# VectorE takes over the rounding of the value tiles from GpSimd, at steps 9 and 12 of each chunk

## The chip, the cores and the metric

The kernel runs on one core of one Trainium2 chip. The metric is the device time of one execution in microseconds; a measurement of this kernel can tell about 0.2% from no change. Five engines work side by side: PE (TensorE), DVE (VectorE), ACT (ScalarE), POOL (GpSimd) and SP, which issues the loads. They meet only at semaphores.

## The reference, cut to what matters

Two transformer layers over 896 tokens of 256 values, with a context of 24,000 keys. Nearly all of the time is the first cross-attention (16 heads of 16 columns). For this change one thing matters: the values `v` are quantised for each column, so that the kernel needs whole numbers `round(v / s)`, and multiplies them with the attention weights, which are themselves quantised to 255 levels.

```python
def _fq_sym(x, axis):
    s = jnp.max(jnp.abs(x), axis=axis, keepdims=True) / 127.0
    q = jnp.clip(jnp.round(x / s), -127.0, 127.0) * s
...
v = _fq_sym(v, axis=2)
attn = jnp.einsum('bhqd,bhkd->bhqk', q, k)
attn = _fq_unsigned(jax.nn.softmax(attn), axis=-1)
out = jnp.einsum('bhqk,bhkd->bhqd', attn, v)
```

## The kernel before

The attention stage's exponentials run from 736 to 4,254 us of the 4,694. The stage walks through 16 heads, each head in 8 chunks of 3,000 keys, each chunk in 24 **steps** of 125 keys: 3,072 steps. While head h is attended to, the row maxima of head h+1 are searched, so that each step has work of both.

In one step each engine does this, in the order in which its program is written:

- **PE**: the scores of the step's 125 keys with 896 queries (two matmuls, L1320); beside them two **pieces** of the next head's scores (L1348, sometimes three to a step, 48 to a chunk), each into one of three PSUM banks; then the sums of earlier steps (L1366 with the rounded weights, L1374 with the exact ones). The sums of steps i-5 and i-4 are begun at an odd step i, and need `r` of both. At steps 14, 16 and 18 it also adds up the whole values of the **next** chunk's `vt` tile (L1425), ahead of that step's scores; before the first of these it waits for `vt_ready` to reach 2.
- **ACT**: the exponentials `e` of the step (L1596, 125 x 896).
- **POOL**: the rounded weights `r` of the step from `e` (L1815, 125 x 896). After steps 1 and 4 it multiplies one half of the next chunk's values `vr` by `v_inv` (`scaled_values`, L316, 125 x 192 each), after steps 7 and 10 it rounds one half of them into `vt` (`whole_values`, L322, 125 x 192 each, f32 to f16) and adds one to `vt_ready`. In the last chunk of a head it makes the next head's shift after step 13 (`turn_shift`, L1802 to L1810).
- **DVE**: for each piece one maximum over a PSUM bank (L1630, 428, 432 or 500 columns), which frees that bank for the third piece after it (`s1_free`). It waits for each piece at L1627. In this stage it does nearly nothing else, the last head apart, where there are no pieces and it makes half of `r` (L1664).

In the last head (`shared` in POOL's program) nothing changes. SP loads the next values into `vr` when `vr_free` is given, which stands behind the second half's rounding.

`pool_done` and `dve_done` make the engine wait until its own instruction has written. Each wait and each `sem_inc` that stands by itself is an instruction of its own in the engine's queue.

Of the kernel before, what the change touches and what calls it, by code (L numbers as in the profile page):

```python
# [54 lines left out]
ROUND = 12582912.0  # L55
# [8 lines left out]
def build(nc, t):  # L64
    f32, bf16, f16 = mybir.dt.float32, mybir.dt.bfloat16, mybir.dt.float16
    ALU, ACT, AX = mybir.AluOpType, mybir.ActivationFunctionType, mybir.AxisListType
    pe, act, dve, pool, sp = nc.tensor, nc.scalar, nc.vector, nc.gpsimd, nc.sync
# [4 lines left out]
    def semaphore(name):  # L72

        return stages[-1].enter_context(nc.semaphore(name))
# [9 lines left out]
    def two(name):  # L84
        return [semaphore(f"{name}{u}") for u in range(2)]

    def sbuf(st, name, shape, dt=f32):
        return st.enter_context(nc.sbuf_tensor(name, shape, dt))
# [9 lines left out]
    def dve_done(ins):  # L98

        ins.then_inc(dve_wrote, 1)  # L100
        dve.wait_ge(dve_wrote, 1).then_inc(dve_wrote, -1)

    def pool_done(ins):
        ins.then_inc(pool_wrote, 1)
        pool.wait_ge(pool_wrote, 1).then_inc(pool_wrote, -1)  # L105
# [20 lines left out]
    def halves_of(w):  # L126
# [23 lines left out]
    vr = sbuf(key_st, "vr", [KT, CT, HDIM])  # L150
# [6 lines left out]
    shift_parts = sbuf(key_st, "shift_parts", [QB, NQB, SROWS], bf16)  # L157
    decay = sbuf(key_st, "decay", [P, 1])
    vr_ld, vr_free, vt_ready = semaphore("vr_ld"), semaphore("vr_free"), semaphore("vt_ready")
    k1_ld, k1_free, k2_ld, k2_free, sk_ld, q1_ld, q1_free, q2_ld, q2_free = (  # L160
        two(n) for n in ("k1_ld", "k1_free", "k2_ld", "k2_free", "sk_ld", "q1_ld", "q1_free", "q2_ld", "q2_free"))
    shift_ready, shift_turned, q2_ready = (semaphore(n) for n in ("shift_ready", "shift_turned", "q2_ready"))
# [84 lines left out]
    VTILES = CT // 2  # L247
# [63 lines left out]
    def scaled_values(h, half):  # L311

        if half == 0:
            pool.wait_ge(vr_ld, 16).then_inc(vr_ld, -16)  # L314
        part = vr[:, half * VTILES:(half + 1) * VTILES, :]
        pool_done(pool.tensor_tensor(part, part,  # L316
                                     v_inv[:, bass.ds(h * HDIM, HDIM)].rearrange("p (o d) -> p o d", o=1)
                                     .to_broadcast([KT, VTILES, HDIM]), ALU.mult))

    def whole_values(x, half):  # L320
        tiles = slice(half * VTILES, (half + 1) * VTILES)
# [758 lines left out]
    STEPS = NCH * CT  # L1080
    MAIN = STEPS - len(EARLY)
    SCALED, WHOLE, CHAINED = (1, 4), (SLOTS - 1, SLOTS + 2), 13
    WEIGHED = (0, 4, 8, 12)
    SUMMED, SUMMED_FIRST = (14, 16, 18), (1, 2, 3)
    VTILES_SUMMED = CT // len(SUMMED)

    def attention():
        st = ExitStack()
        vt = [vt0, sbuf(st, "vt1", [KT, CT, HDIM], f16)]
# [34 lines left out]
        v_free, cb_ld, cb_free = (two(n) for n in ("v_free", "cb_ld", "cb_free"))  # L1124
# [70 lines left out]
        def over_chunks(chunk):  # L1195

            for j in range(NCH):
                chunk(j, j % 2, j == 0, j == NCH - 1)
# [422 lines left out]
        def dve_program():  # L1621
# [17 lines left out]
            def copy_shifts(half, y, pair):  # L1639
                lo, hi = ((0, BANK), (BANK, TOK))[half]  # L1640
                ps = turn.next()
                dve.wait_ge(shift_turned, 1).then_inc(shift_turned, -1)
                if pair:
                    rows = slice(ROWS1, ROWS1 + SROWS)
                    dve_done(dve.tensor_copy(q1[1 - y][rows, lo:hi], ps[rows, 0:hi - lo]))
                copied = dve.tensor_copy(q2[y][0:SROWS, lo:hi], ps[0:SROWS, 0:hi - lo])
                if half == 0:
                    copied.then_inc(s1_free, 1)
                else:
                    dve_done(copied)  # L1650
                    dve.sem_inc(s1_free, 1)
                    dve.sem_inc(q2_ready, 1)
# [96 lines left out]
            def head(h1, h2, finished, y, more):  # L1749
                first, second = h1 is not None, h2 is not None  # L1750

                def chunk(j, u, head_start, last):
                    if not first and head_start:
                        weights()
                    for i in range(CT):
                        step = j * CT + i
                        todo = pieces(step, finished is not None, more) if first else []
                        if not first and i % 2 == 1:
                            rounded(j, i)
                        if not first and i in WEIGHED:  # L1760
                            weigh_context(j * 2 + WEIGHED.index(i) // NC, WEIGHED.index(i) % NC)
                        if not first:
                            kept_sums(j, i)
                        if first and step == MAIN:
                            dve.tensor_reduce(run_max[:, :], maxima[y][:, :, :], axis=AX.X, op=ALU.max).then_inc(max_ready, 1)
                        if first and step - MAIN in SHIFTED:
                            copy_shifts(SHIFTED.index(step - MAIN), y, not more)
                        for ahead, n in todo:
                            piece(n, 1 - y if ahead else y)

                over_chunks(chunk)
# [26 lines left out]
        def pool_program():  # L1798
            def turn_shift(h1):

                pool.wait_ge(max_ready, 1).then_inc(max_ready, -1)
                pool_done(pool.tensor_tensor(shift[:, :], run_max[:, :],  # L1802
                                             sq[:, :, bass.ds(h1, 1)].rearrange("p b o -> p (b o)"), ALU.mult))
                pool_done(pool.tensor_scalar(shift[:, :], shift[:, :], -1.0, LOG255, ALU.mult, ALU.add))
                for part in range(2):
                    pool_done(pool.tensor_copy(shift_parts[:, :, part], shift[:, :]))
                    rest = shift[:, :] if part == 0 else shift_parts[:, :, 2]
                    pool_done(pool.tensor_tensor(rest, shift[:, :], shift_parts[:, :, part], ALU.subtract))
                pool_done(pool.tensor_copy(shift_parts[:, :, 3:5], shift_parts[:, :, 0:2]))
                pool.tensor_copy(shift_parts[:, :, 5], shift_parts[:, :, 0]).then_inc(shift_ready, 1)  # L1810

            def rounded(n, i):
                step = n * CT + i
                pool.wait_ge(e_wrote[step // STEPS % 2], step % STEPS + 1)
                pool.tensor_scalar(r[i % SLOTS][:, :, :], e[i % SLOTS][0:KT, :, :], 1.0, HALFWORD, ALU.mult, ALU.add)\  # L1815
                    .then_inc(r_ready, 1)

            def chunk(n, u, h, shared):

                for i in range(CT):  # L1820
                    if not shared or i % 2 == 0:
                        rounded(n, i)
                    if n % NCH == NCH - 1 and i == CHAINED and n // NCH < HEADS - 1:
                        turn_shift(n // NCH + 1)
                    if h is not None and i in SCALED:
                        scaled_values(h, SCALED.index(i))
                    if h is not None and i in WHOLE:
                        if i == WHOLE[0]:
                            pool.wait_ge(v_free[1 - u], 1).then_inc(v_free[1 - u], -1)
                        whole_values(vt[1 - u], WHOLE.index(i))  # L1830

            pool.sem_inc(v_free[1], 1)
            pool_done(pool.memset(zeros[:, :], 0.0))
            for u in range(2):
                pool_done(pool.memset(zt[u][:, :, :], 0.0))
                pool_done(pool.memset(zt[u][:, :, HDIM:], 1.0))
                pool_done(pool.affine_select(out=zt[u][:, :, HDIM:], in_=zt[u][:, :, HDIM:], compare_op=ALU.is_ge,
                                             fill=0.0, base=KT - 1, pattern=[[0, CT]], channel_multiplier=-1))
            pool.sem_inc(ones_ready, 1)
            pool_done(pool.memset(one[:, :], 1.0))  # L1840
            pool_done(pool.memset(head_sel[:, :], 1.0))
            pool_done(pool.affine_select(out=head_sel[:, :], in_=head_sel[:, :], compare_op=ALU.is_ge, fill=0.0,
                                         base=0, pattern=[[1, DIM]], channel_multiplier=-HDIM))
            pool_done(pool.affine_select(out=head_sel[:, :], in_=head_sel[:, :], compare_op=ALU.is_ge, fill=0.0,
                                         base=HDIM - 1, pattern=[[-1, DIM]], channel_multiplier=HDIM))
            for n in range(1, HEADS * NCH + 1):
                chunk(n - 1, (n - 1) % 2, n // NCH if n < HEADS * NCH else None, n > (HEADS - 1) * NCH)
            pool.wait_ge(vr_free, 1).then_inc(vr_free, -1)
# [607 lines left out]
```

## Time and profile before

| | |
|---|---|
| timed runs | 4693.1, 4701.27 and 4703.33 us, median 4701.27 us |
| span of the profiled execution | 4694.3 us (no time of its own is given beside it; the median is 7.0 us above the span) |
| busy, share of the span | PE 96%, DVE 86%, POOL 79%, ACT 77% |
| TensorE's granted clock | 0.9 or more of full speed in nearly every slice of the span, 1.00 in the windows of the attention stage below |
| DMA | 57 GB/s over the span, about 34 GB/s in the attention stage |

A busy share is an average over the span. In the attention stage PE, DVE, ACT and POOL are all busy for nine tenths or more, so the share does not say who waits for whom; the order of events inside a chunk does.

### The profile page before, as it was taken

The numbers are of one execution on the slowest core, as the hardware profiler recorded it, in microseconds if no ns is written. First come the engines' busy times: TensorE is split into PE (matmuls) and PEld (weight loads), VectorE is DVE, ScalarE is ACT, GpSimd is POOL, SyncE is SP. The second block draws the span as 40 slices with busy tenths as digits, with TensorE's granted clock in tenths as the row PEclk, the third lists the DMA queues.
The fourth block names the chain that finished last, engine by engine and source line by source line (L and its number), as shares of the span: only waits on it lengthen the run. The fifth ranks groups of instructions, "written<-read, shape, count | busy, mean of one in ns | idle before, by whom it ended". The sixth has DMA issues, their size and how long they took to land. (4 is left out here: it accounts for less than half of the span.)

```text
span 4694.3 us, 152400 instructions
## 1 busy us (share of the span) xinstructions
PE 4491.6 (96%) x54943; PEld 2034.4 (43%) x54943; DVE 4053.7 (86%) x7370; ACT 3591.9 (77%) x4027; POOL 3701.5 (79%) x4040
## 2 busy tenths in 40 slices
PE   7999998999999999999999999999999999888999
PEld 5666663333333333333333333333333333334655
DVE  6778888999999999999999999999999999774333
ACT  3555557889989898999898988989899989873121
POOL 5777777899999999999999999999999999762000
PEclk9999998999999999999999999999999999988999
DMA  3455542111111111111111111111111111442000
GB/s 100 152 160 168 166 148 57 35 33 34 33 35 31 36 34 33 34 33 33 35 32 35 32 35 34 33 35 32 36 33 34 33 33 32 142 153 90 0 38 8
DMA packets 222780, 268.90 MB, mean 57 GB/s; under 512 B 34366, under 2 KB 202809, under 8 KB 221289
## 3 DMA queue, kind: packets, MB, share of 16 engines
q1 hardware_dynamic: 167529, 203.57, 15.2%
q10 hardware_dynamic: 54528, 55.60, 3.7%
q8 instruction: 464, 7.60, 0.7%
q14 instruction: 259, 2.12, 0.1%
HBM read 174.57 MB, written 82.97 MB: 55 GB/s over the span
## 5 line engine op out<-in xcount | busy, mean ns | idle before, releaser
L1596 ACT ACTIVATE e_home<-ps_scores,sk 125x896 f32<-125x896 f32 x3072 | 3033.2, 1007 | 274.9 <-ACTq L1590 136.0
L1630 DVE TENSOR_REDUCE unit_max<-ps_maxima 128x1 f32<-128x428 f32 (+2 forms) x5760 | 3135.9, 607 | 88.8 <-DVEq L1627 72.5
L1815 POOL TENSOR_SCALAR r<-e_home 125x896 f32<-125x896 f32 x2976 | 2771.1, 950 | 337.7 <-ACT e_home L1596 143.8
L1374 PE MATMUL ps_maxima<-e_home,zt 126*17 126x224 f32 x24576 | 1712.1, 354 | 9.6 <-PEq L1358 7.3
L1348 PE MATMUL ps_maxima<-k_home,q 48*128 48x428 bf16 (+2 forms) x5760 | 1596.9, 350 | 12.1 <-PEq L1347 0.5
L1320 PE MATMUL ps_scores<-q,k_home 54*128 54x448 bf16 x5760 | 1589.2, 355 | 5.3 <-PEq L1505 2.9
L1366 PE MATMUL ps_maxima<-r,vt 125*16 125x224 f16 x12288 | 855.5, 268 | 39.2 <-PEq L1360 21.0
L1320 PEld LDWEIGHTS ps_scores<-q,k_home 54*128 54x128 bf16 x5760 | 329.3, 95 | 950.5 <-issue 765.9
L1374 PEld LDWEIGHTS ps_maxima<-e_home,zt 126*17 126x17 f32 x24576 | 628.7, 96 | 17.1 <-issue 15.2
L1366 PEld LDWEIGHTS ps_maxima<-r,vt 125*16 125x16 f16 x12288 | 297.7, 85 | 766.2 <-issue 764.2
L1348 PEld LDWEIGHTS ps_maxima<-k_home,q 48*128 48x128 bf16 x5760 | 527.2, 93 | 197.6 <-issue 51.1
L2029 ACT ACTIVATE gate<-ps_maxima 128x448 f32<-128x448 f32 x74 | 40.2, 543 | 318.5 <-ACTq L2028 318.5
L689 DVE TENSOR_REDUCE unit_max<-ps_q 128x1 f32<-128x500 f32 x322 | 211.1, 669 | 79.2 <-DVEq L688 78.1
L1966 PE MATMUL ps_maxima<-hT,gu_w 128*128 128x448 f32 (+1 forms) x592 | 254.6, 555 | 8.1 <-PEq L2003 8.1
L517 PE MATMUL ps_k<-e_home 128*125 128x256 f32 x768 | 253.6, 413 | 0.0
L517 PE MATMUL ps_v<-e_home 128*125 128x256 f32 x768 | 234.1, 387 | 0.0
L322 POOL TENSOR_SCALAR vt<-vr 125x192 f16<-125x192 f32 x256 | 224.9, 879 | 0.4 <-POOLq L105 0.4
L942 ACT ACTIVATE krows<-ps_q 128x1000 bf16<-128x1000 bf16 x192 | 184.0, 1006 | 50.0 <-ACTq L941 49.9
L2040 DVE TENSOR_TENSOR weighted<-ps_maxima,gate 128x448 f32<-128x448 f32 x70 | 43.7, 624 | 194.2 <-DVEq L2039 194.1
L1594 ACT ACTIVATE zt<-ps_scores 32x128 f32<-32x128 f32 x384 | 103.8, 270 | 107.2 <-ACTq L1590 98.2
L316 POOL TENSOR_TENSOR vr<-vr,v_inv 125x192 f32<-125x192 f32 x256 | 159.6, 624 | 10.5 <-POOLq L314 10.2
L517 PEld LDWEIGHTS ps_v<-e_home 128*125 128x125 f32 x768 | 147.6, 192 | 23.1
(278 smaller groups left out, 2976.8 us busy)
## 6 DMA issues: line engine op xcount, KB each, us to landing
k_rows<-krows ACTq DMA_DIRECT2D x48, 1000.0 KB, 6.8
k_home<-k_rows SPq DMA_DIRECT2D x408, 93.8 KB
k_home<-k_rows SPq DMA_DIRECT2D x120, 281.2 KB
e_home<-in_ctxT SPq DMA_DIRECT2D x48, 500.0 KB, 4.0
vr<-v_raw SPq DMA_DIRECT2D x128, 187.5 KB
cb<-in_ctxT SPq DMA_DIRECT2D x16, 1500.0 KB, 6.0
v_raw<-e_home SPq DMA_DIRECT2D x12, 1000.0 KB
v_raw<-vb SPq DMA_DIRECT2D x12, 1000.0 KB
```

The costliest lines, as they stand in the source:

```text
L322: pool_done(pool.tensor_scalar(x[:, tiles, :], vr[:, tiles, :], ROUND, ROUND, ALU.add, ALU.subtract))
L517: last = [pe.matmul(ps[:, i, :], cx[u][:, c, tile], wkv[:, c, lo:lo + DIM], start=(c == 0 and lo > 0), stop=(c == NC - 1)) for ps, lo in h ...
L689: top = dve.tensor_reduce(unit_max[:, b, n:n + 1], first_bank(n, b)[:, 0:GK], axis=AX.X, op=ALU.max)
L942: copied = act.activation(rows[u][:, :, i * KT:(i + 1) * KT], pst[copied_turns.next()][:, :, 0:KT], ACT.Copy)
L1320: made = pe.matmul(score_banks(i)[:, g, :], k2[u][:, i * KT:i * KT + P], q2[y][:, g * HALF:(g + 1) * HALF], start=True, stop=True, tile_po ...
L1348: pe.matmul(ps[:, 0:hi - lo], q1[y][rows, b * QB:(b + 1) * QB], k1[u][rows, lo:hi], start=True, stop=True, tile_position=(ROWS1, 0)).then_ ...
L1366: made = pe.matmul(psav[c:c + HDIM, lo:hi], vt[u][:, i + s, :], words[:, g, 2 * lo:2 * hi:2], start=False, stop=False, skip_group_check=Tr ...
L1374: made = pe.matmul(psav[c:c + WIDE, lo:hi], zt[u][0:ONES_ROW + 1, i + s, :], e[(i + s) % SLOTS][0:ONES_ROW + 1, g, lo:hi], start=head_firs ...
L1596: act.activation(e[i % SLOTS][0:KT, :, :], score_banks(i)[0:KT, :, :], ACT.Exp, scale=sk[u][:, i:i + 1]).then_inc(e_wrote[h % 2], 1)
L1630: top = dve.tensor_reduce(maxima[y][:, b, slot:slot + 1], ps[:, 0:hi - lo], axis=AX.X, op=ALU.max)
L1815: pool.tensor_scalar(r[i % SLOTS][:, :, :], e[i % SLOTS][0:KT, :, :], 1.0, HALFWORD, ALU.mult, ALU.add)\
L1966: last = pe.matmul(ps[0:n, 0:HALF], ffn.gu_w[:, x, at:at + n], hT[:, c, g * HALF:(g + 1) * HALF], start=(c == 0), stop=(c == NC - 1))
```

## The change

The two roundings of 125 x 192 leave POOL's steps 7 and 10 and go to DVE's steps 9 and 12, ahead of the pieces of those steps, in the 120 chunks that have pieces. POOL gives `v_scaled` after each of its two multiplications, and DVE waits for it. DVE also takes over the wait for the free `vt` tile and the increments of `vt_ready` and `vr_free`.

```diff
+    def round_values(x, half):
+        tiles = slice(half * VTILES, (half + 1) * VTILES)
+        dve.wait_ge(v_scaled, 1).then_inc(v_scaled, -1)
+        rounded = dve.tensor_scalar(x[:, tiles, :], vr[:, tiles, :], ROUND, ROUND, ALU.add, ALU.subtract)
+        if half == 0:
+            rounded.then_inc(vt_ready, 1)
+        else:
+            dve_done(rounded)
+            dve.sem_inc(vt_ready, 1)
+            dve.sem_inc(vr_free, 1)
...
+    ROUNDED = (9, 12)
...
+                        if first and i in ROUNDED:
+                            if i == ROUNDED[0]:
+                                dve.wait_ge(v_free[1 - u], 1).then_inc(v_free[1 - u], -1)
+                            round_values(vt[1 - u], ROUNDED.index(i))
                         for ahead, n in todo:
                             piece(n, 1 - y if ahead else y)
...
                     if h is not None and i in SCALED:
                         scaled_values(h, SCALED.index(i))
-                    if h is not None and i in WHOLE:
+                        if not shared:
+                            pool.sem_inc(v_scaled, 1)
+                    if h is not None and i in WHOLE and shared:
```

On DVE the first searched head's first chunks were one unbroken row of maxima:

```order
L1630 TENSOR_REDUCE unit_max<-ps_maxima 128x1 [waits s1_ready] x384
L1765 TENSOR_REDUCE run_max<-unit_max 128x7 [waits dve_wrote]
L1630 TENSOR_REDUCE unit_max<-ps_maxima 128x1 [waits s1_ready] x15
L1646 CAST q_1<-ps_maxima 6x512 [waits shift_turned]
L1630 TENSOR_REDUCE unit_max<-ps_maxima 128x1 [waits s1_ready] x3
```

Now the same place in DVE's queue begins like this (line numbers are those of the changed kernel, L325 is the rounding):

```order
L1644 TENSOR_REDUCE unit_max<-ps_maxima 128x1 [waits s1_ready] x20
L325 TENSOR_SCALAR vt<-vr 125x192 [waits v_free1,v_scaled]
L1644 TENSOR_REDUCE unit_max<-ps_maxima 128x1 [waits s1_ready] x6
L325 TENSOR_SCALAR vt<-vr 125x192 [waits v_scaled]
L1644 TENSOR_REDUCE unit_max<-ps_maxima 128x1 [waits dve_wrote,s1_ready]
L1644 TENSOR_REDUCE unit_max<-ps_maxima 128x1 [waits s1_ready] x44
```

The maxima behind the second rounding wait for `dve_wrote`, that is, for the rounding's own write. On POOL one chunk stood like this before, from the first multiplication to the end of the chunk:

```order
L316 TENSOR_TENSOR vr<-vr,v_inv 125x192 [waits vr_ld]
L1815 TENSOR_SCALAR r<-e_home 125x896 [waits pool_wrote,e_wrote0]
L1815 TENSOR_SCALAR r<-e_home 125x896 [waits e_wrote0] x2
L316 TENSOR_TENSOR vr<-vr,v_inv 125x192
L1815 TENSOR_SCALAR r<-e_home 125x896 [waits pool_wrote,e_wrote0]
L1815 TENSOR_SCALAR r<-e_home 125x896 [waits e_wrote0] x2
L322 TENSOR_SCALAR vt<-vr 125x192 [waits v_free0]
L1815 TENSOR_SCALAR r<-e_home 125x896 [waits pool_wrote,e_wrote0]
L1815 TENSOR_SCALAR r<-e_home 125x896 [waits e_wrote0] x2
L322 TENSOR_SCALAR vt<-vr 125x192
L1815 TENSOR_SCALAR r<-e_home 125x896 [waits pool_wrote,e_wrote0]
L1815 TENSOR_SCALAR r<-e_home 125x896 [waits e_wrote0] x14
```

And so it stands now:

```order
L317 TENSOR_TENSOR vr<-vr,v_inv 125x192 [waits vr_ld]
L1833 TENSOR_SCALAR r<-e_home 125x896 [waits pool_wrote,e_wrote0]
L1833 TENSOR_SCALAR r<-e_home 125x896 [waits e_wrote0] x2
L317 TENSOR_TENSOR vr<-vr,v_inv 125x192
L1833 TENSOR_SCALAR r<-e_home 125x896 [waits pool_wrote,e_wrote0]
L1833 TENSOR_SCALAR r<-e_home 125x896 [waits e_wrote0] x20
```

Two instructions a chunk have left POOL's queue, and the twenty rounded weights behind the second multiplication follow one another without a break.

## Rows read from the trace of the kernel before

**Rows 1.** The page's engines: busy us (share of the span) xinstructions.
```profile
PE 4491.6 (96%) x54943; PEld 2034.4 (43%) x54943; DVE 4053.7 (86%) x7370; ACT 3591.9 (77%) x4027; POOL 3701.5 (79%) x4040
```
**Rows 2.** The page's costliest groups: xcount, busy us, mean ns of one, idle before.
```profile
L1630 DVE TENSOR_REDUCE unit_max<-ps_maxima 128x1 f32<-128x428 f32 (+2 forms) x5760 | 3135.9, 607 | 88.8 <-DVEq L1627 72.5
...
L322 POOL TENSOR_SCALAR vt<-vr 125x192 f16<-125x192 f32 x256 | 224.9, 879 | 0.4 <-POOLq L105 0.4
```
**Rows 3.** PE in order of time, a chunk's steps 8, 9, 13, 14: start us, us.
```profile
2093.37 0.36 PE L1320 MATMUL ps_scores<-q,k_home 54*128 54x448 bf16 x1
...
2094.44 0.36 PE L1320 MATMUL ps_scores<-q,k_home 54*128 54x448 bf16 x1
...
2098.74 0.36 PE L1320 MATMUL ps_scores<-q,k_home 54*128 54x448 bf16 x1
...
2100.46 0.22 PE L1425 MATMUL ps_scores<-vt,less 125*32 125x64 f16 x2 [0.56 <-ACT e_home L1596]
2100.61 0.36 PE L1320 MATMUL ps_scores<-q,k_home 54*128 54x448 bf16 x1
```
**Rows 4.** POOL in order of time, the same chunk, from r of step 5 on.
```profile
2092.79 2.74 POOL L1815 TENSOR_SCALAR r<-e_home 125x896 f32<-125x896 f32 x3 [0.20 <-POOLq L105]
2095.49 0.86 POOL L322 TENSOR_SCALAR vt<-vr 125x192 f16<-125x192 f32 x1
2096.62 2.74 POOL L1815 TENSOR_SCALAR r<-e_home 125x896 f32<-125x896 f32 x3 [0.27 <-POOLq L105]
2099.33 0.85 POOL L322 TENSOR_SCALAR vt<-vr 125x192 f16<-125x192 f32 x1
```
**Rows 5.** Windows from score 13 to score 14, eight chunks of one head: their sum.
```profile
sum 13.97, PE 10.58 PEld 4.35 DVE 13.18 ACT 11.82 POOL 11.16; mean PE 1.32 PEld 0.54 DVE 1.65 ACT 1.48 POOL 1.39
```
**Rows 6.** The same windows in a head that comes four heads later.
```profile
sum 13.48, PE 10.52 PEld 4.28 DVE 13.07 ACT 11.76 POOL 10.67; mean PE 1.31 PEld 0.54 DVE 1.63 ACT 1.47 POOL 1.33
```
**Rows 7.** PE in order of time, steps 19 and 20 of a head's last chunk.
```profile
2268.03 0.36 PE L1320 MATMUL ps_scores<-q,k_home 54*128 54x448 bf16 x1
...
2269.97 0.28 PE L1366 MATMUL ps_maxima<-r,vt 125*16 125x224 f16 x4 [1.40 <-PEq L1360]
...
2270.78 0.36 PE L1320 MATMUL ps_scores<-q,k_home 54*128 54x448 bf16 x1
```
**Rows 8.** POOL in the same chunk, the next head's shift behind r of step 13.
```profile
2265.13 0.21 POOL L1802 TENSOR_TENSOR shift<-run_max,sq 128x7 f32<-128x7 f32 x1
...
2267.99 3.64 POOL L1815 TENSOR_SCALAR r<-e_home 125x896 f32<-125x896 f32 x4
```
**Rows 9.** PE, two scores of another chunk with three pieces between them.
```profile
2124.39 0.36 PE L1320 MATMUL ps_scores<-q,k_home 54*128 54x448 bf16 x1
...
2125.95 0.36 PE L1320 MATMUL ps_scores<-q,k_home 54*128 54x448 bf16 x1
```
**Rows 10.** DVE in order of time, the two maxima of step 8 of rows 3.
```profile
2093.89 1.11 DVE L1630 TENSOR_REDUCE unit_max<-ps_maxima 128x1 f32<-128x428 f32 x2
```
**Rows 11.** Windows from score 9 to POOL's first rounding, L1815 alone, eight chunks.
```profile
2068.23:2068.76 0.53, 0.53 (x1) 1.00 0.00 0
...
sum 7.71, POOL 7.71; mean POOL 0.96
```
**Rows 12.** DVE in order of time, SBUF to SBUF: key stage, then last head.
```profile
101.96 0.41 DVE L675 TENSOR_SCALAR kparts<-k_scaled 125x512 bf16<-125x512 f32 x1
...
4100.23 0.80 DVE L1664 TENSOR_SCALAR r<-e_home 125x896 f32<-125x896 f32 x1 [0.47 <-ACT e_home L1596]
4102.45 0.63 DVE L1664 TENSOR_SCALAR r<-e_home 125x896 f32<-125x896 f32 x1 [1.42 <-ACT e_home L1596]
```
**Rows 13.** POOL in order of time, the last head, beside those.
```profile
4099.38 1.17 POOL L1815 TENSOR_SCALAR r<-e_home 125x896 f32<-125x896 f32 x1 [0.43 <-ACT e_home L1596]
4101.60 0.94 POOL L1815 TENSOR_SCALAR r<-e_home 125x896 f32<-125x896 f32 x1 [1.04 <-ACT e_home L1596]
```
**Rows 14.** DVE behind a maximum with a wait and three increments.
```profile
2042.40 0.56 DVE L1765 TENSOR_REDUCE run_max<-unit_max 128x7 f32<-128x392 f32 x1 [0.42 <-DVEq L101]
```

More of the change, by code:

```diff
@@ L159, in build @@
     vr_ld, vr_free, vt_ready = semaphore("vr_ld"), semaphore("vr_free"), semaphore("vt_ready")
+    v_scaled = semaphore("v_scaled")
     k1_ld, k1_free, k2_ld, k2_free, sk_ld, q1_ld, q1_free, q2_ld, q2_free = (
```

## The prediction

> **What bounds the kernel now.** The page's engines come first [rows 1]: PE 96%, DVE 86%, POOL 79%. That says only that no engine has much room. The groups come second [rows 2]: DVE spends 3136 us on 5760 maxima of 0.61 us each, and POOL 225 us on the roundings that the change moves, 0.88 us each. What a rounding costs or gives is not its own length, though, but what waits for it; so the third view is the order of events in one chunk.
>
> PE's steps are 1.07 us long where nothing holds them (2093.37 to 2094.44), but from score 13 to score 14 it is 1.87 us [rows 3]. PE then runs L1425 at 2100.46, which needs both halves of `vt`. POOL's second rounding begins at 2099.33 and ends at 2100.18 [rows 4]; its wait and its increment of `vt_ready` fill the time up to there. So the row's releaser (an exponential) is only the last that the profile could name; it is `vt_ready` that PE waits for. POOL is late because the roundings stand among the rounded weights. Over the eight chunks of a head the stretch from score 13 to score 14 sums to 13.97 us [rows 5], in another head to 13.48 us [rows 6], against 8 x 1.07 = 8.56: **5.41 and 4.92 us are lost in a head, 5.17 on average**.
>
> In a head's last chunk there is a second loss. Step 19 lasts 2.75 us (2268.03 to 2270.78), with PE idle for 1.40 us ahead of L1366 [rows 7]. It needs `r` of step 15. POOL starts the shift at 2265.13 and the weights of step 14 at 2267.99, four in 3.64 us, thus 0.90 apart [rows 8]; `r` of step 15 ends at 2267.99 + 0.90 + 0.94 = 2269.83, and PE goes on at 2269.97. That is 2.75 - 1.07 = **1.68 us a head**.
>
> How closely DVE is tied to PE: a chunk step with a third piece lasts 2125.95 - 2124.39 = 1.56 us, 0.49 more than 1.07 [rows 9]. Two maxima back to back take 1.11 us where one takes 0.59, so they start 0.52 apart and overlap by 0.08 [rows 10]. An added 0.52 us of DVE thus costs PE 0.49: a piece needs the bank that the third maximum before it frees, and there is hardly slack. I take for added DVE work W a cost of W - 0.05 (0.03 from this pair, the rest for the short gap that DVE has between two steps).
>
> **The change, part by part, for one head of eight chunks.**
>
> *Taken from POOL.* After step 5 it makes weights without a break, 0.90 apart against steps of 1.07, so it catches up. `vt_ready` comes from DVE at step 12, over a step ahead of PE's need. Gain 5.17. In the last chunk `r` of step 13 would end 2.71 us after score 13: that is where `r` of step 7 stands when POOL is not late, 0.53 + 0.04 behind score 9 [rows 11], two steps after score 7. The shift and the weights of 14 and 15 take 2.86 + 0.90 + 0.94, to 7.4 us after score 13. Step 19's sums come 1.07 + 0.60 (the second rounding's cost, below) + 5 x 1.07 + 0.48 = 7.5 us after it. So that wait goes too, by little: gain 1.68. Sum 6.85 us.
>
> *First rounding, DVE's step 9.* No row shows a 125 x 192 one on DVE. SBUF to SBUF, a 512-element one takes 0.41 and an 896-element one 0.63 [rows 12]; the line through both gives 0.23 at 192. Below it is bounded by nothing, above by 0.41. But these instructions also wait for POOL. At 4100.23 DVE took 0.80, not 0.63: POOL's instruction beside it ran until 4099.38 + 1.17 = 4100.55, 0.32 longer. At 4102.45 POOL's had 0.09 left (to 4102.54), and DVE took its 0.63 [rows 12, 13]. So it takes R + 0.48 where POOL has R left, that is, its own length with 0.15 overlapped. For 192 elements: R + 0.08, at least 0.23.
>
> R in this change: DVE is free at 2093.89 + 1.11 - 0.08 = 2094.92 [rows 10], 0.48 after score 9 (2094.44 [rows 3]). POOL is then in `r` of step 7, 2.74 us after 2092.79, to 2095.53, which is 0.04 behind the start of its next instruction [rows 4]. The windows from score 9 to that start are 0.53 us in the head's first chunk and (7.71 - 0.53)/7 = 1.03 on average in the others [rows 11]: R = 0.09 and 1.03 + 0.04 - 0.48 = 0.59. The two new increments of `v_scaled` make POOL later still: behind a wait alone it stood idle for 0.20 us, behind a wait and one increment for 0.27 [rows 4], so 2 x 0.07 = 0.14. R = 0.23 and 0.73; the rounding takes 0.31 and 0.81, adds W = 0.23 and 0.73 (0.08 overlapped by the next maximum) and costs 0.18 and 0.68. Sum 0.18 + 7 x 0.68 = 4.94. The waits for `v_free` and `v_scaled` are free: both are given some steps before.
>
> The Trainium skill, "SBUF — State Buffer", section "Who interferes with whom", says that whoever takes the port pair shared by VectorE and GpSimd first keeps it for its whole instruction and the other fully blocks. Read strictly it would give R + 0.23 here, not R + 0.08: 7 x 0.15 us a head more, 16 us in all, 4761 us. I go by the row.
>
> *Second rounding, step 12.* PE has been delayed at step 9, so POOL has caught up: `r` of step 10 ends (2.71 after score 10, of which the delay of 0.68 has to be taken) at about 2.71 - 2.14 - 0.68 = -0.1 from score 12, and `r` of step 11 starts 2.71 - 0.94 = 1.77 after score 11, 0.70 after score 12. DVE comes at 0.48, between the two: 0.23 us and no wait. But `dve_done` stands behind it, with two increments and the next piece's wait. Such a row exists: behind a maximum with its own wait and three increments DVE stood idle for 0.42 us [rows 14], as many instructions as here. W = 0.23 + 0.42 = 0.65, cost 0.60, 4.80 in eight chunks. Increment and wait for `vr_free` go over to DVE about as early as before; the load of 187.5 KB that it releases is wanted a chunk later and stays hidden. PE's, ACT's and SP's programs stay as they are.
>
> *Sum.* 4.94 + 4.80 - 6.85 = +2.89 us a head, x 15 heads = **+43 us**. Against the profile's own span that is 4694.3 + 43 = 4737; its median run is 7.0 above the span, so 4745 us.
>
> The Trainium skill, "VectorE: DVE Perf Modes", section "The DRAIN you can't avoid", has it that a semaphore after each instruction costs nothing extra. The 0.42 us [rows 14] speaks against that here; what it would give is the third rival.
>
> **The rivals.**
> - *The second rounding waits for POOL too.* If PE is delayed less than I say, or POOL's weights fall otherwise, it meets on average half of 0.94 us: it takes 0.47 + 0.08 = 0.55, 0.32 more, x 120 = 38 us: **4783**. For it: POOL is busy in most of each step. Against: the gap worked out above.
> - *The first rounding finds POOL idle.* Then it costs 0.23 - 0.08 - 0.05 = 0.10, not 0.68: 4.1 us a head less, **4683**, faster than before. It is decided at R below 0.15, and the windows say 0.59 in seven chunks of eight.
> - *The wait and increments behind the second rounding lie under other work.* It then adds 0.23 - 0.08 and costs 0.10 instead of 0.60: 60 us less, **4685**. For it: a single wait ahead of each maximum is hidden today. Against: the 0.42 us. (It is what the rule just named, of the Trainium skill's "VectorE: DVE Perf Modes", amounts to here.)
> - *PE does not feel DVE at all*, since three banks lie between them: only the gain remains, 15 x 6.85 = 103 us, **4598**. The step with three pieces speaks against it.
> - *Gain and cost cancel*, both read a few tenths wrong: 4692 to 4711. It needs 0.36 us a chunk in all.
>
> **How the numbers follow.** My forecast (4720 to 4770 by itself: each rounding 0.1 us cheaper or dearer is 24 us) has 55%, the second rounding's wait 13%, cancelling 15%, the idle POOL 6%, the free queue 8%, no effect on PE 3%. The range runs from 4700 to 4795: it holds the forecast, its dearer neighbour and most of cancelling, and leaves out the cases below. Slower by over 0.2% (which is about what can be told from no change): 0.70. Within: 0.13. Faster: 0.17.
>
> **What would show it.** Right: score 13 to score 14 no longer waits for `vt_ready` but for a piece's bank; step 19 of a head's last chunk shrinks to about 1.1 us; the first rounding on DVE takes about 0.8 us in seven chunks of eight and 0.3 in one, the second 0.23 followed by 0.4 idle; steps 10 and 13 get longer by about 0.7 and 0.6 us. Wrong: roundings that all take 0.25 us, or steps 10 and 13 of 1.07 us. The weakest numbers are R, which moves with POOL's lateness, and the cost W - 0.05.

## The result and the profile after

| | before | after |
|---|---|---|
| median of the timed runs | 4699.77 us (4693.1 to 4703.33, 4 runs) | 4775.28 us (4769.4 to 4782.01, 4 runs) |
| span of the profiled execution | 4694.3 us | 4770.9 us |

The ratio is 1.0161, interval 1.0147 to 1.0176: the kernel became slower by 75.5 us. The forecast was 4745 us and slower. (The median before is that of four runs; three of them are those given ahead of the prediction.)

The page's engines of the changed kernel, which answer to [rows 1]:

```profile
PE 4542.9 (95%) x54943; PEld 2038.2 (43%) x54943; DVE 4145.2 (87%) x7610; ACT 3595.1 (75%) x4027; POOL 3526.0 (74%) x3800
```

DVE gained 240 instructions and 91.5 us of busy time, POOL lost 240 and 175.5 us. By busy time alone the change looks like a fair trade with an engine that still has 13% to spare. PE's waits tell more. The groups by line for PE, first the pieces of the changed kernel, then those of the kernel before (count, busy us, mean ns, idle us ahead of them and what ended it):

```profile
L1362 PE MATMUL ps_maxima<-k_home,q 48*128 48x428 bf16 (+2 forms) x5760 | 1627.7, 350 | 92.7 <-PEq L1361 78.8
```

```profile
L1348 PE MATMUL ps_maxima<-k_home,q 48*128 48x428 bf16 (+2 forms) x5760 | 1596.9, 350 | 12.1 <-PEq L1347 0.5
```

PE now stands idle for 93 us ahead of the pieces, 79 of them at the wait for a free bank (L1361), where it stood for 12. The chunk of [rows 3] in order of time shows how. PE of the changed kernel (start us, us; in brackets the idle time before it):

```profile
2130.87 0.36 PE L1334 MATMUL ps_scores<-q,k_home 54*128 54x448 bf16 x1
...
2131.95 0.36 PE L1334 MATMUL ps_scores<-q,k_home 54*128 54x448 bf16 x1
...
2132.91 0.34 PE L1362 MATMUL ps_maxima<-k_home,q 48*128 48x432 bf16 x1 [0.41 <-PEq L1361]
...
2133.77 0.36 PE L1334 MATMUL ps_scores<-q,k_home 54*128 54x448 bf16 x1
...
2135.94 0.36 PE L1334 MATMUL ps_scores<-q,k_home 54*128 54x448 bf16 x1
...
2136.78 0.37 PE L1362 MATMUL ps_maxima<-k_home,q 48*128 48x500 bf16 x1 [0.29 <-PEq L1361]
...
2137.57 0.22 PE L1439 MATMUL ps_scores<-vt,less 125*32 125x64 f16 x2
2137.72 0.36 PE L1334 MATMUL ps_scores<-q,k_home 54*128 54x448 bf16 x1
```

The first two rows are scores 9 and 10, 1.08 us apart. Score 11 comes 1.82 us behind score 10, with PE idle at the bank wait at 2132.91. From score 13 (2135.94) to score 14 (2137.72) it is 1.78 us, nearly the 1.87 of [rows 3], for another reason. Before, PE was idle ahead of the sum over the next values (L1425); here its counterpart, L1439, has no idle time and the piece ahead of it has. DVE and POOL of the changed kernel in the same stretch:

```profile
2130.32 1.12 DVE L1644 TENSOR_REDUCE unit_max<-ps_maxima 128x1 f32<-128x428 f32 x2
2131.35 0.92 DVE L325 TENSOR_SCALAR vt<-vr 125x192 f16<-125x192 f32 x1
2132.18 3.23 DVE L1644 TENSOR_REDUCE unit_max<-ps_maxima 128x1 f32<-128x428 f32 x6
2135.33 0.24 DVE L325 TENSOR_SCALAR vt<-vr 125x192 f16<-125x192 f32 x1
2136.02 3.33 DVE L1644 TENSOR_REDUCE unit_max<-ps_maxima 128x1 f32<-128x432 f32 x6 [0.44 <-DVEq L1641]
```

```profile
2130.30 4.56 POOL L1833 TENSOR_SCALAR r<-e_home 125x896 f32<-125x896 f32 x5
2135.54 0.94 POOL L1833 TENSOR_SCALAR r<-e_home 125x896 f32<-125x896 f32 x1 [0.68 <-ACT e_home L1610]
```

The first rounding takes 0.92 us for 0.25 us of work: it starts at 2131.35 and ends at 2132.27, 0.13 behind the POOL instruction in which it started (the second of the five, 0.90 apart: 2130.30 + 0.90 + 0.94 = 2132.14). The second falls into a gap of POOL's, 2134.86 to 2135.54, and takes 0.24. Behind it DVE idles for 0.44 us at the wait in L1641 (the next piece's), with its own wait and two increments ahead of it in the queue. From the start of the rounding to the next maximum it is 0.83 and 0.69 us, and of that PE loses 1.82 - 1.07 = 0.75 one step later and, against the 1.18 us that this step takes without a wait (e3 below), 0.60. All roundings of the changed kernel by line (ns: least, median, most):

```profile
L325 DVE TENSOR_SCALAR vt<-vr x240: 244/278/994, 752.2 to 4092.8; 125x192 f16<-125x192 f32 x120
```

Across the 120 chunks the first roundings have medians of 0.25 us in a head's first chunk and 0.79 to 0.91 us in the other seven. Of the second, 112 take under 0.3 us. The forecast had 0.31, 0.81 and 0.23.

To see what each step of a chunk gained or lost, I took the starts of all 2,880 steps of the attention stage (the first of each step's two score matmuls) from each trace. The table sums, over the 120 chunks, how much longer a step was than in the kernel before, in us; it covers the experiments too. "13 + 14" holds the effect of the second rounding, which in a head's last chunk is felt one step later.

| kernel | step 10 | 13 + 14 | 19 | all 24 steps |
|---|---|---|---|---|
| changed kernel | +68.4 | +27.8 | -19.8 | +81.2 |
| e3_no_rounding | 0.0 | -53.9 | -20.1 | -70.6 |
| e1_first_only | +60.4 | -55.6 | -19.3 | -10.9 |
| e2_second_only | -0.4 | +58.2 | -19.5 | +43.5 |
| e4_no_own_wait | +66.1 | -41.9 | -20.0 | +5.6 |
| e5_no_port | +25.9 | -43.6 | -20.1 | -35.6 |
| e6_at_12_13 | +1.4 | +10.5 | -20.0 | -4.9 |
| e7_one_at_12 | +1.9 | -29.3 | -19.4 | -41.2 |
| e8_one_less | +66.4 | +13.2 | -20.5 | +63.8 |
| e9_one_at_13 | +1.4 | -12.9 | -19.9 | -30.5 |

The three columns hold nearly all of it. What is left (4.8 us in the changed kernel) is mostly step 16, where a handful of the 120 chunks have a single stall of 0.3 to 1.8 us. The last head, which the change leaves alone, moved by -6.1 to +3.1 us between traces. I have found no cause for either.

### The profile page after: what moved, and what is told of

Read it like the earlier page. It is cut to its first block and busy times, and to the rows that moved or that the text cites. A ratio compares the mean times of both kernels' runs of the same rounds, so it can differ in the third digit from the quotient of the medians.

```text
span 4770.9 us, 152640 instructions
## 1 busy us (share of the span) xinstructions
PE 4542.9 (95%) x54943; PEld 2038.2 (43%) x54943; DVE 4145.2 (87%) x7610; ACT 3595.1 (75%) x4027; POOL 3526.0 (74%) x3800
## 5 line engine op out<-in xcount | busy, mean ns | idle before, releaser
L1362 PE MATMUL ps_maxima<-k_home,q 48*128 48x428 bf16 (+2 forms) x5760 | 1627.7, 350 | 92.7 <-PEq L1361 78.8
L1380 PE MATMUL ps_maxima<-r,vt 125*16 125x224 f16 x12288 | 854.6, 267 | 20.4 <-PEq L1372 19.5
L1388 PEld LDWEIGHTS ps_maxima<-e_home,zt 126*17 126x17 f32 x24576 | 628.4, 96 | 20.5 <-issue 19.1
L1986 PEld LDWEIGHTS ps_maxima<-hT,gu_w 128*128 128x128 f32 (+1 forms) x592 | 110.7, 192 | 94.3 <-issue 90.5
```

Of the source, the lines that this page charges most:

```text
L1362: pe.matmul(ps[:, 0:hi - lo], q1[y][rows, b * QB:(b + 1) * QB], k1[u][rows, lo:hi], start=True, stop=True, tile_position=(ROWS1, 0)).then_ ...
L1380: made = pe.matmul(psav[c:c + HDIM, lo:hi], vt[u][:, i + s, :], words[:, g, 2 * lo:2 * hi:2], start=False, stop=False, skip_group_check=Tr ...
L1388: made = pe.matmul(psav[c:c + WIDE, lo:hi], zt[u][0:ONES_ROW + 1, i + s, :], e[(i + s) % SLOTS][0:ONES_ROW + 1, g, lo:hi], start=head_firs ...
L1986: last = pe.matmul(ps[0:n, 0:HALF], ffn.gu_w[:, x, at:at + n], hT[:, c, g * HALF:(g + 1) * HALF], start=(c == 0), stop=(c == NC - 1))
```

## The experiments

Theory A is the prediction's: each rounding costs PE what it holds DVE, the first through the POOL instruction that it meets, the second through its own wait and increments; POOL's relief is real but small. B says that the relief is small or that one half of the change is harmless. C says that the wait and increments behind the second rounding are hidden. D says that the first rounding's cost is its place in the queue and not POOL. In e3 and e5 a part of the quantisation of the values is left out (all of it, and that of a chunk's first half), so their times are not times of the whole computation. The diffs are against the changed kernel where nothing else is said. Each ratio is taken against runs of the kernel before that were timed beside the experiment (medians 4695.3 to 4697.5 us), so a difference of ratios and a difference of medians can disagree by some us.

**e3_no_rounding** sets the baseline: neither engine rounds, the semaphores go their way.

```diff
-                        if first and i in ROUNDED:
-                            ... round_values(vt[1 - u], ROUNDED.index(i))
+                    if h is not None and i == WHOLE[0] and not shared:    # POOL
+                        pool.wait_ge(v_free[...], 1).then_inc(v_free[...], -1)
+                        pool.sem_inc(vt_ready, 2)
+                        pool.sem_inc(vr_free, 1)
```

> Neither engine rounds the values in the 120 chunks (vt keeps older contents, so the values' quantisation is left out); POOL gives vt_ready and vr_free at its step 7. This is the relief of POOL without DVE's cost. Theory A (a rounding costs PE what it holds DVE, and the relief was read too high because score 13 to 14 is longer than 1.07 us by itself): the relief is about 4.5 us a head at step 13 and 1.7 at step 19, so about 90 us below the kernel before, near 4610 us, and score 13 to 14 lasts about 1.13 us. Theory B (the relief is much smaller than read, since something else would hold PE next; the roundings on DVE are cheap): not below 4660 us.

Measured: 4626.61 us (4623.68 to 4629.92), ratio 0.9851, interval 0.9836 to 0.9865. B's 4660 is out, and A's 4610 was 17 us too low: the relief is 70 us and not 90. The windows from score 13 to score 14 of e3, eight chunks of the head of [rows 5]:

```profile
sum 9.29, PE 9.29 PEld 4.85 DVE 9.21 ACT 8.28 POOL 8.17; mean PE 1.16 PEld 0.61 DVE 1.15 ACT 1.04 POOL 1.02
```

PE has no idle time left there, and yet the window is 1.16 us and not 1.07: score 14 has L1439 and the pieces ahead of it. That is the floor of this step, and the relief ends at it. By the ratios (1.0161 and 1 against 0.9851) the two roundings cost 3.1% or 146 us on DVE, and 1.5% or 70 us on POOL.

**e1_first_only** and **e2_second_only** divide the change: one rounding on DVE, the other on POOL as before. POOL gives `v_scaled` once a chunk, and in e1 PE gives `vr_free`, as in e4 below.

```diff
-                        if first and i in ROUNDED:
+                        if first and i == ROUNDED[0]:       # e1; e2: ROUNDED[1], without the wait for v_free
...
-                    if h is not None and i in WHOLE and shared:
+                    if h is not None and i in WHOLE and (shared or i == WHOLE[1]):   # e2: WHOLE[0]
```

> Only the first half's rounding is on DVE, at step 9; the second stays on POOL at step 10, and PE gives vr_free. Theory A: step 10 costs some 0.57 us a chunk as in the changed kernel (68 us in all), but POOL's second rounding is then done before PE's step 14, so the stall there (65 us) and most of that at step 19 (20 to 25 us) are gone: 4675 to 4695 us. Theory B (the second half is harmless, the loss is the first): near 4775 us.

> Only the second half's rounding is on DVE, at step 12, with its own wait and increments; the first stays on POOL at step 7. Theory A: PE has not been held at step 10, so POOL is still late when DVE comes and the rounding takes about 0.4 us instead of 0.25; with the 0.5 us behind it step 13 costs about 0.85 to 0.9 us a chunk (105 us) against the relief of 65 and 20 us: 4705 to 4735 us. Theory B: the second half costs next to nothing and the relief stays: about 4640 us.

Measured, e1: 4687.36 us (10 runs, 4676.76 to 4695.85), ratio 0.9982 (0.9972 to 0.9991). e2: 4743.92 us (4737.18 to 4749.64), ratio 1.01 (1.0085 to 1.0115). The roundings on DVE by line, e1 and then e2:

```profile
L325 DVE TENSOR_SCALAR vt<-vr x120: 248/702/1041, 749.7 to 3991.9; 125x192 f16<-125x192 f32 x120
```

```profile
L325 DVE TENSOR_SCALAR vt<-vr x120: 248/491/1045, 752.2 to 4051.2; 125x192 f16<-125x192 f32 x120
```

In e1 the first rounding costs 60 us at step 10, and the relief, 55.6 us at steps 13 and 14, comes in full: one rounding fewer on POOL is enough for it. So the relief is there once, while each rounding on DVE is paid for by itself. e2 was 9 us dearer than A's range. Without the first rounding's delay the second meets POOL too: at its start POOL is in an instruction in all 120 chunks, with a median of 0.38 us left, and in 110 of them the rounding takes over 0.3 us (median 491 ns instead of 250). That is the prediction's rival of the second rounding that waits, seen in a neighbouring kernel. e1's 4687 and e2's 4744 rule out B, which had 4775 and 4640.

**e4_no_own_wait** takes away what stands behind the second rounding, and nothing else. PE gives `vr_free` in its place, once the sums over the new tile are made.

```diff
-        if half == 0:
-            rounded.then_inc(vt_ready, 1)
-        else:
-            dve_done(rounded)
-            dve.sem_inc(vt_ready, 1)
-            dve.sem_inc(vr_free, 1)
+        rounded.then_inc(vt_ready, 1)
...
+                            if not own and part == 0:
+                                pe.sem_inc(vr_free, 1)
```

> The changed kernel, but the second rounding gives vt_ready itself, as the first does, without a wait for its own write and without increments of their own; PE gives vr_free at step 14. Theory A: of some 0.73 us that DVE lost there 0.5 to 0.55 go, 60 to 66 us in 120 chunks: 4708 to 4716 us, and step 13 returns to about 1.3 us. Theory C (the wait for its own write is hidden by the wait for the next piece anyway): no change, 4775 us.

Measured: 4701.72 us (10 runs, 4696.18 to 4710.96), ratio 1.0016 (1.0006 to 1.0025). Steps 13 and 14 give 27.8 + 41.9 = 69.7 us back, 0.58 us a chunk, for three instructions that compute nothing; the medians differ by 74 us, the ratios by 68. C, with 4775, is out. A had 60 to 66 us, so it missed too, by 6 us: the three instructions cost more than it said. With them gone the second rounding costs -41.9 - (-53.9) = 12 us over e3, 0.10 a chunk. The rounding is then as good as hidden; its bookkeeping was not.

**e8_one_less** asks whether that is the wait's latency alone: it takes away one stand-alone increment of the three instructions; PE gives `vr_free` as in e4.

```diff
-            dve.sem_inc(vr_free, 1)
```

> The changed kernel with its own wait and the increment of vt_ready, but PE gives vr_free, so that one instruction less stands between the second rounding and the next maximum on DVE. Theory A1 (each such instruction costs DVE its turn in the queue, some 0.09 us): 0.09 x 120 = 11 us less than the changed kernel, 4760 to 4768 us. Theory A2 (the wait for its own write is the whole price, increments are hidden): 4772 to 4778 us.

Measured: 4761.1 us (4752.66 to 4763.55), ratio 1.0141 (1.0125 to 1.0158). It saves 14 us by the medians and 14.6 us, 0.12 us a chunk, by the table's steps 13 and 14, but only 9 us by the ratios, and the two ratios' intervals overlap. The trace settles what the times leave open. DVE of e8 in one chunk, to be read beside the 0.44 us at 2136.02 of the changed kernel:

```profile
2124.49 0.25 DVE L325 TENSOR_SCALAR vt<-vr 125x192 f16<-125x192 f32 x1
2125.09 2.22 DVE L1645 TENSOR_REDUCE unit_max<-ps_maxima 128x1 f32<-128x432 f32 x4 [0.35 <-DVEq L1642]
```

Over the 120 chunks the median idle time behind the second rounding fell from 442 to 350 ns. So an increment that stands alone has a price of its own in DVE's queue, 0.09 us, which is A1's number; by the times it lies between 0.08 and 0.12. The other 55 us of e4's gain are the second increment and the wait for DVE's own write together, which no run separates.

**e5_no_port** tests the first rounding. It is e4 with another instruction at the same place: a maximum over each 16 of the same 192 values of `vr`, which writes 12 numbers a partition. The diff is against e4.

```diff
+        if half == 0:
+            rounded = dve.tensor_reduce(tops[:, :], vr[:, tiles, :], axis=AX.X, op=ALU.max)
+        else:
             rounded = dve.tensor_scalar(x[:, tiles, :], vr[:, tiles, :], ROUND, ROUND, ALU.add, ALU.subtract)
```

> As e4_no_own_wait, but at step 9 DVE makes a maximum over each 16 columns of the same half of vr (125 x 192 read, 125 x 12 written) in place of the rounding, so the first half's quantisation is left out. In the key stage a maximum over 512 SBUF columns took 1.0 us whatever POOL did, so this one should be as long each time, some 0.35 to 0.45 us. Theory A (the first rounding is long because it waits for POOL's instruction): the wait of 0.4 to 0.65 us goes, step 10 costs 0.2 to 0.3 us a chunk in place of 0.55, and the time is 4660 to 4675 us against 4702. Theory D (DVE is held there by its place in the queue or by the waits ahead of it): step 10 costs the same, 4702 us.

Measured: 4665.89 us (4659.09 to 4673.67), ratio 0.994 (0.9923 to 0.9956). The two instructions of e5 by line:

```profile
L327 DVE TENSOR_REDUCE tops<-vr x120: 340/342/346, 751.7 to 3969.1; 125x12 f32<-125x192 f32 x120
L329 DVE TENSOR_SCALAR vt<-vr x120: 248/249/901, 755.2 to 3975.1; 125x192 f16<-125x192 f32 x120
```

At the same place the reduction never takes over 346 ns, though it is longer than an undisturbed rounding, and though POOL is in an instruction at its start in all 120 chunks, with a median of 0.67 us left. Step 10 costs 25.9 us instead of e4's 66.1. D, with 4702, is out. The step's cost also checks the prediction's rule: 0.34 - 0.08 - 0.05 = 0.21 us a chunk against 25.9/120 = 0.216. The other runs agree. With W the measured mean time from a rounding's start to DVE's next instruction, 120 x (W - 0.05) comes within 1.5 us of the table for each first rounding at step 9 (W = 0.63 in the changed kernel: 70 against 68.4) and within 6 us of what steps 13 and 14 took over e3 for the others (e2, W = 1.01: 115 against 112). The Trainium skill, "SBUF — State Buffer", section "Who interferes with whom", says that a DVE instruction with a single SBUF input shares no port with GpSimd unless it runs in one of the modes that use both ports. The two rows agree with it, taking the rounding to be in such a mode.

**e6_at_12_13** moves both roundings to steps 12 and 13, into POOL's gap, on top of e4.

```diff
-    ROUNDED = (9, 12)
+    ROUNDED = (12, 13)
```

> As e4_no_own_wait, with the two roundings at steps 12 and 13. In the run without roundings POOL has 0.1 us or less left when DVE comes at these two steps (0.5 to 0.6 us at step 9). Theory A: both roundings take 0.25 us, each costs 0.1 to 0.15 us a chunk, 24 to 36 us in all over the 4627 us of the run without roundings: 4650 to 4665 us. Theory D: the steps do not matter, 4702 us.

Measured: 4691.76 us (10 runs, 4684.6 to 4703.29), ratio 0.9992 (0.9982 to 1.0001). That is 27 us above the range of A, and also below D's 4702 (the ratio of e4 is 1.0016, and the intervals do not touch): neither had the number. Step 10 lost its cost (+1.4) as A expected, but steps 13 and 14 took 64.4 us over e3. DVE and then POOL of e6 in one chunk, where score 13 is at 2095.14:

```profile
2094.56 0.36 DVE L325 TENSOR_SCALAR vt<-vr 125x192 f16<-125x192 f32 x1
2094.84 1.10 DVE L1641 TENSOR_REDUCE unit_max<-ps_maxima 128x1 f32<-128x432 f32 x2
2095.87 1.02 DVE L325 TENSOR_SCALAR vt<-vr 125x192 f16<-125x192 f32 x1
2096.81 1.68 DVE L1641 TENSOR_REDUCE unit_max<-ps_maxima 128x1 f32<-128x428 f32 x3
```

```profile
2094.78 2.00 POOL L1830 TENSOR_SCALAR r<-e_home 125x896 f32<-125x896 f32 x2
```

The first rounding delays DVE by a quarter of a microsecond, and so the second arrives 0.73 us behind score 13, where POOL starts its next `r` 0.70 behind it (the second of these two runs from 2095.84). It is 0.03 us late and waits for the whole instruction. DVE and POOL are both tied to PE's beat, so such a near miss comes again and again: in 60 of the 120 chunks the second rounding met a POOL instruction, with a median of 0.59 us left. The first was not quite free either: 59 of its 120 took over 0.3 us. I had placed each rounding by the old timing and forgotten that the first shifts the second.

**e7_one_at_12** therefore rounds all 384 values in one instruction at step 12, **e9_one_at_13** the same at step 13. Both are on top of e4, and POOL gives `v_scaled` once a chunk.

```diff
-    ROUNDED = (9, 12)
+    ROUNDED = (12,)      # e9: (13,)
...
+        rounded = dve.tensor_scalar(x[:, :, :], vr[:, :, :], ROUND, ROUND, ALU.add, ALU.subtract)
+        rounded.then_inc(vt_ready, 2)
```

> As e4_no_own_wait, with one rounding of 125 x 384 at step 12 and one increment of v_scaled on POOL. Theory A: it takes about 0.35 us without a wait, costs 0.2 to 0.25 us a chunk, 24 to 30 us in all: 4650 to 4660 us. Theory D: half the queue's cost of e4 goes and the rest stays, about 4665 to 4690 us.

> As e7_one_at_12, with the one rounding of 125 x 384 at step 13. In the run without roundings POOL has 0.1 us left when DVE comes there, except in one chunk of eight (0.7 us); DVE's rounding ends at 0.85 us of a step of 1.07 to 1.18. Theory A: its wait for POOL is again absent, and vt_ready comes just ahead of PE's step 14, so the time is that of step 12, 4650 to 4668 us. Rival: vt_ready comes too late by the signal's way from DVE to PE, and each chunk loses 0.1 us more: 4668 to 4685 us.

Measured, e7: 4657.48 us (4651.7 to 4659.65), ratio 0.9915 (0.99 to 0.9929). e9: 4669.01 us (4665.26 to 4677.07), ratio 0.9946 (0.993 to 0.9962), just above A's upper end and in the rival's range. DVE of e7 in one chunk, and its roundings by line:

```profile
2078.78 1.12 DVE L1640 TENSOR_REDUCE unit_max<-ps_maxima 128x1 f32<-128x432 f32 x2
2079.82 0.39 DVE L324 TENSOR_SCALAR vt<-vr 125x384 f16<-125x384 f32 x1
2080.13 2.20 DVE L1640 TENSOR_REDUCE unit_max<-ps_maxima 128x1 f32<-128x432 f32 x4
```

```profile
L324 DVE TENSOR_SCALAR vt<-vr x120: 346/351/1047, 754.6 to 3962.4; 125x384 f16<-125x384 f32 x120
```

384 values take 0.35 us where 192 take 0.25, so one instruction is cheaper than two, and it has no queue behind it. It costs -29.3 - (-53.9) = 24.6 us over e3, 0.205 us a chunk. e7 beats both kernels: 0.85% faster than the one before and 2.4% faster than the changed one. It differs from the changed kernel in three things: the work is one piece, it lies in POOL's gap, and nothing stands behind it. (POOL also gives one increment less; that share was not measured by itself.)

The trace of e9 says which of its two theories holds. DVE and then POOL in a head's third chunk, where score 13 is at 2114.26:

```profile
2114.76 0.88 DVE L324 TENSOR_SCALAR vt<-vr 125x384 f16<-125x384 f32 x1
```

```profile
2114.48 0.94 POOL L1829 TENSOR_SCALAR r<-e_home 125x896 f32<-125x896 f32 x1 [0.16 <-ACT e_home L1606]
```

The rounding waits for POOL again. In 32 of the 120 chunks it took over 0.4 us, 29 of them a head's third or last chunk. Steps 13 and 14 of e9 cost 16.4 us more than those of e7, and chunks 3, 6 and 8 of the heads, the ones with such roundings (but for a single one in chunk 2), account for 18.4 of it; the other five together are 1.9 us cheaper than in e7. The rival would have cost every chunk 0.1 us, so its range was met by accident: what failed is A's premise that the wait is absent at step 13.

## Why the prediction was right, and where it was off

The direction and the range were right, and the mechanism held step by step. The size was 30 us short of 4775 (34 us by the spans), on a forecast change of 43: it is outside the 4720 to 4770 that the prediction gave its main case with 55%, and inside the range because the range reached up to 4795 for the rival of the second rounding's wait, which did not come. The table says in which terms the sum was off: the reliefs by 29 us, the second rounding by 10, and the first by 6 the other way, so that by luck a part of the error cancelled.

- **POOL's relief at step 13 to 14** (77.6 us forecast, 53.9 measured, by e3). This is the step that was off most: "8 x 1.07 = 8.56" as the length of eight such windows without a wait. In e3, without any wait, the mean over all heads is 1.178 us, 9.42 for eight: 0.86 x 15 = 13 us less to gain. The two heads of [rows 5, 6] average 13.73, all fifteen average 13.34, another 6 us. And step 14 gave back 4.9 us. Together 24 of the missing 34.
- **Relief at step 19** (25.2 us forecast, 19.8 measured). The wait for the late `r` goes, as the prediction has it, but the step's floor was again taken as 1.07. The window of step 19 in a head's last chunk of the changed kernel (its length, then busy us of the engines):

```profile
2309.97:2311.43 1.46, 1.45 (x24) 0.64 (x21) 1.46 (x4) 1.46 (x2) 1.46 (x3) 1.00 0.00 0
```

  It is 1.46 us with all four engines busy throughout. The step went from 2.80 to 1.48 us on average over the heads, and is 1.47 in e3: nothing was left to gain.
- **First rounding** (74 us forecast, 68.4 measured). Over the trace of the changed kernel, in 119 of 120 chunks POOL was in an instruction when the rounding started, with a median of 0.69 us left (forecast 0.73). Wherever that was over 0.25 us the rounding took R + 0.11 us, nearly the same to the nanosecond (112 to 113 in the middle eight tenths). The prediction took R + 0.08 from [rows 12, 13]. The strict full block of the Trainium skill's "SBUF — State Buffer", "Who interferes with whom", would give R + 0.25 with the measured length. The trace agrees with that section on the block itself; 0.14 us of the rounding nevertheless lie beside POOL's instruction. The result of 4775 us lies nearer to the 4761 that the strict reading gave than to 4745, but for another reason; its own term was worse than the one I took.
- **Second rounding** (72 us forecast, 27.8 - (-53.9) = 81.7 measured). Its place was foreseen well: POOL idle from 0.01 us before score 12 to 0.67 behind it, where the prediction had -0.1 and 0.70, and 0.24 us for the instruction. Its tail was 0.44 us instead of 0.42 in the chunk shown. On average over the heads 0.72 to 0.80 us pass from its start to the next maximum, by chunk of the head (forecast: 0.65). With e4's 12 us for the bare instruction the tail alone is worth 70 us.
- **The rivals.** The free queue (4685) is what the Trainium skill's "VectorE: DVE Perf Modes", "The DRAIN you can't avoid", would come to here if what it says of a semaphore held for these instructions; e4 measured those instructions at some 70 us. The section speaks of a semaphore behind each instruction. Where the increment rides on the instruction itself this kernel agrees: in e4 the next maximum typically starts 0.17 us after the 0.25 us rounding does, ahead of its end. It does not hold for what stands here, a wait on the engine's own write and increments that are instructions by themselves. The idle POOL (4683) fell by the medians above, PE untouched by DVE (4598) by the steps of 1.82 and 1.78 us. Gain and cost do not cancel (4692 to 4711): the costs are 150 us, the reliefs 74. The second rounding's wait (4783) did not come: 96 of 120 met no POOL instruction, and the others one with 0.17 us left (median). Its number, 8 us from the result, was close by accident.
- **What the view of waits said.** That PE would wait for a bank and no longer for `vt_ready` at step 13 was right, and step 10 and step 13 grew by 0.57 and, against e3, 0.60 us on average, where 0.7 and 0.6 had been announced.

The terms add up: 68.4 + 81.7 - 53.9 - 19.8 = 76.4 us over the steps named, plus 4.8 elsewhere in the chunks, less 6.1 in the last head, is 75.1; the spans differ by 76.6.

## What to carry to other kernels

Where two engines share buffers in a tight ring, price an added instruction by the time from its start to the next one's, semaphore instructions and a neighbour's port included, and not by its own length: here 0.25 us of work cost 0.57 and 0.68 us. A stalled step's gain is measured against what that very step takes without its wait, so look for its other contents before taking the neighbour's length as floor. When moving work into a gap, recompute where the gap and the arrival will be after the move: 0.03 us on the wrong side cost a whole instruction of the neighbour.

## What the runs showed of the hardware

- Engines were said above to meet only at semaphores; these two also meet without one. A 125 x 192 f32 to f16 rounding on DVE takes 0.25 us alone and R + 0.11 behind a running POOL instruction with R left (98 of the 120 first roundings of the changed kernel, all within 3 ns); 384 columns take 0.35 alone and R + 0.21 (32 roundings of e9). In both, 0.14 us overlap. The waiting DVE goes ahead of POOL's next queued instruction: in no chunk of the changed kernel did it wait for a second one (994 ns at most). POOL loses nothing that its records show: behind those 98 its next instruction ends 903 ns after the one that DVE waited for, and 902 beside the reduction of e5.
- A reduction that reads the same SBUF tile and writes 12 numbers took 340 to 346 ns in all 120 chunks (e5).
- The wait for DVE's own write and two stand-alone increments cost 0.58 us a chunk (e4), one of the increments 0.09 by the idle time behind the rounding and 0.08 to 0.12 by the times (e8), while the rounding itself, 0.25 us, cost 0.10 without them.
